# Reordering a launch and moving half of a normalisation to GpSimd, in a four-stage graph and expert kernel

## The edit

- `ln_finish` of group 0 runs on VectorE, right behind its statistics, and signals with `a_ln0`; GpSimd's batches are now (1), (2 to 4), (5 to 7).
- Groups 4 to 7 are normalised whole by GpSimd, 32 instructions of 128x128, behind its last batch; VectorE and ScalarE normalise groups 0 to 3 only. TensorE waits for the new semaphore `z_xn3` for these.
- The launch is reordered on all engines: normalisation, statistics, gates, products. The gate's bias (`z_bias`) is separated from the rest of the gate (`z_gate`).
- In the loop over `p`: VectorE's `begin` of half 0 stands ahead of `b1_norm` in turn 4; in turn 1 `b1_store` stands ahead of `a_sum`, and TensorE's `z_products` one product later.
- The second scatter of layer 2 lets its first four tiles go without a wait, and the others four tiles earlier.
- TensorE's `rank` and ScalarE's copies of it in the second half of layer 4 stand two tiles later.

```diff
-        LN_BATCHES = ((0, 1), (1, 4), (4, 8))
+        LN_BATCHES = ((1, 2), (2, 5), (5, 8))
+        LATE = NA // HALVES
 # GpSimd
             for first, end in LN_BATCHES:
                 pool.wait_ge(a_st, end)
                 ln_finish(8 * first, 8 * end, True, a_ln)
+            pool.wait_ge(a_ln, len(LN_BATCHES))
+            for g in range(LATE, NA):
+                for t in range(8 * g, 8 * g + 8):
+                    ins = pool.tensor_scalar(XN[:, t, :], X[:, t, :], MEAN[:, t:t + 1], RSTD[:, t:t + 1],
+                                             ALU.subtract, ALU.mult)
+                ins.then_inc(z_xn3, 1)
...
                     if (layer, half) == (0, 1):
-                        pool.wait_ge(b2_h, 1 + 5 * (t - NH) // 8)
+                        if t >= NH + 4:
+                            pool.wait_ge(b2_h, 1 + 5 * (t - NH - 4) // 8)
 # ScalarE
             z_norm(0)
             z_copy(0)
+            z_norm(1)
             z_tanh(0)
-            a_gated(0, 0, 16)
-            for g in range(1, 4):
-                z_norm(g)
-            for g in range(1, 4):
-                z_copy(g)
+            z_copy(1)
+            a_gated(0, 0, 8)
+            z_norm(2)
+            z_norm(3)
+            z_copy(2)
+            a_gated(0, 8, 16)
+            z_copy(3)
...
-            z_norm(4)
-            z_norm(5)
...
                     if c == 1:
                         b1_part_copy(2 * p)
-                        if p < 2:
-                            z_tanh(2 + p)
-                        if p == 0:
-                            z_norm(6)
-                            z_norm(7)
+                    if c == 2 and p < 2:
+                        z_tanh(2 + p)
...
-                if i == RANK_TILE:
+                if i == RANK_TILE + 2:
                     route_copies(1, rd, 1)
 # TensorE
             z_products(0)
             z_transposes(1)
+            z_products(1)
             z_transposes(2)
-            z_products(1)
             z_transposes(3)
...
-                if p == 1:
-                    pe.wait_ge(rb.st, b)
-                if p < 2:
+                if p == 0:
                     z_products(4 + b)
                     z_transposes(5 + b)
                 b1_up(b + 1, 0)
+                if p == 1:
+                    pe.wait_ge(rb.st, b)
+                    z_products(4 + b)
+                    z_transposes(5 + b)
...
-                if i == RANK_TILE:
+                if i == RANK_TILE + 2:
                     rank(1, rd, 1)
 # VectorE
             z_stats(0)
+            dve.wait_ge(a_st, 1)
+            ln_finish(0, 8)
+            dve.scalar_tensor_tensor(NMR[:, 0:8], MEAN[:, 0:8], -1.0, RSTD[:, 0:8], ALU.mult, ALU.mult).then_inc(a_ln0, 1)
             z_stats(1)
-            z_stats(2)
             z_norm(0)
-            for g in range(3, 6):
+            for g in range(2, 5):
                 z_stats(g)
+            z_norm(1)
+            z_stats(5)
             dve.wait_ge(wa_in, WA_ALL)
+            z_bias(0)
             z_gate(0)
             z_stats(6)
             z_stats(7)
-            for g in range(1, 4):
-                z_norm(g)
+            z_norm(2)
+            z_norm(3)
             a_bias(0)
             a_sum(0)
             a_finish(0)
+            z_bias(1)
+            z_gate(1)
...
             b1_norm(0)
-            z_norm(4)
-            z_norm(5)
-            z_gate(1)
             a_bias(1)
...
             for p in range(NA):
                 if p > 0:
                     b1_store(2 * p - 2)
+                if p == NA // HALVES:
+                    b1_store(2 * p - 1)
+                    in_b[0].begin()
                 if p == NA // HALVES + 1:
                     in_b[0].counts()
                     in_b[0].places()
                     in_b[0].rows(0)
                 if p + 1 < NA:
                     b1_norm(p + 1)
-                if p == NA // HALVES:
-                    b1_store(2 * p - 1)
-                    in_b[0].begin()
                 if p + 2 < NA:
                     a_bias(p + 2)
+                if p == 1:
+                    b1_store(2 * p - 1)
+                if p + 2 < NA:
                     a_sum(p + 2)
-                if p > 0 and p != NA // HALVES:
+                if p > 1 and p != NA // HALVES:
                     b1_store(2 * p - 1)
-                if p == 0:
-                    z_norm(6)
-                    z_norm(7)
+                if p < 2:
+                    z_bias(2 + p)
```

More of the change, by code:

```diff
@@ L204, in build @@
         a_rstd = sem("a_rstd_pool")
-        LN_BATCHES = ((0, 1), (1, 4), (4, 8))
+        LN_BATCHES = ((1, 2), (2, 5), (5, 8))
+        a_ln0 = sem("a_rstd_first")
+        z_xn3 = sem("z_normed_pool")
+        LATE = NA // HALVES
         GATE_BATCHES = ((0, 1), (1, 4), (4, 6), (6, 8))
@@ L682, in z_norm @@
             def z_norm(g):
-                act.wait_ge(a_ln, batch_of(g, LN_BATCHES) + 1)
+                if g == 0:
+                    act.wait_ge(a_ln0, 1)
+                else:
+                    act.wait_ge(a_ln, batch_of(g, LN_BATCHES) + 1)
                 for t in range(8 * g + 4, 8 * g + 8):
@@ L943, in z_transposes @@
                 for h in range(2):
-                    pe.wait_ge((z_xn, z_xn2)[h], g + 1)
+                    if g < LATE:
+                        pe.wait_ge((z_xn, z_xn2)[h], g + 1)
+                    else:
+                        pe.wait_ge(z_xn3, g - LATE + 1)
                     if g > 0:
@@ L961, in a_mix @@
                 xv = XN[:, 8 * g:8 * g + 8, :].rearrange("p (b c) d -> p b c d", c=MC)
-                pe.wait_ge(z_xn, g + 1)
-                pe.wait_ge(z_xn2, g + 1)
+                if g < LATE:
+                    pe.wait_ge(z_xn, g + 1)
+                    pe.wait_ge(z_xn2, g + 1)
+                else:
+                    pe.wait_ge(z_xn3, g - LATE + 1)
                 if g > 0:
@@ L1359, in z_norm, with z_bias @@
             def z_norm(g):
-                dve.wait_ge(a_ln, batch_of(g, LN_BATCHES) + 1)
+                if g > 0:
+                    dve.wait_ge(a_ln, batch_of(g, LN_BATCHES) + 1)
                 norm_tiles(8 * g, 8 * g + 4, z_xn)
-            def z_gate(i):
+            def z_bias(i):
                 first, end = GATE_BATCHES[i]
@@ L1369, in z_gate @@
                                   bcast(gb_sb[:, :, :], 1, n // MC), ALU.add).then_inc(z_zb, 1)
+            def z_gate(i):
+                first, end = GATE_BATCHES[i]
+                lo, hi = 8 * first, 8 * end
                 dve.wait_ge(z_th, i + 1)
```

## The computation

```python
# 1. gated graph layer (adj is used for both directions)
msg_in   = (adj @ xn + bias_in)  * sigmoid(xn @ gate_w_in  + gate_b_in)
msg_out  = (adj @ xn + bias_out) * sigmoid(xn @ gate_w_out + gate_b_out)
msg_loop = xn * sigmoid(xn @ loop_gate)
x = x + relu(msg_in + msg_out + msg_loop)
# 2. top-1 of 8 experts, shared hidden layer
H = gelu(layernorm(x) @ W1 + b1)                  # 128 -> 512
probs = softmax(H @ Wg + bg); e = argmax(probs)
x = x + probs[e] * (H @ Wd[e] + bd[e])
# 3. two graph convolutions, then LSTMs over windows of 1, 2, 3 and 4 nodes
h = relu(adj @ (xn @ Wg0 + bg0)); h = relu(adj @ (h @ Wg1 + bg1))
x = x + lstm_windows(h)
# 4. top-2 of 8 experts, each with its own silu(x @ w1) * (x @ w3) @ w2
x = x + moe(layernorm(x))
```

## Baseline

| what | value |
|---|---|
| median of three runs | 1270.89 us (1268.64 to 1271.48) |
| the profiled execution | 1268.92 us, span 1267.2 us, granted clock 0.929 |
| TensorE, VectorE, ScalarE, GpSimd busy | 84%, 46%, 43%, 38% of the span |
| TensorE busy from 20 to 30 us, from 80 to 90 us, from 200 to 220 us | 4.2 of 10, 7.5 of 10, 4.1 of 20 us |
| VectorE busy from 30 to 40 us, from 160 to 180 us | 9.8 of 10, 18.9 of 20 us |
| TensorE clock granted, 10 to 20 us, 30 to 50 us, 50 to 70 us | 1.00, 0.50, 1.00 |
| one tile normalised (128x128) on VectorE, on ScalarE | 0.27 us, 0.40 us |
| one 128x128 select on GpSimd at the start | 0.29 us |

### Its profile

The page is one execution under the profiler, slowest core; times in us unless marked ns, Lnnn a source line. Parts: engine busy times, 40 slices in busy tenths (PEclk is TensorE's granted clock), DMA queues, the critical chain, the costliest instruction groups (busy, mean ns, idle before and its releaser), DMA issues.

```text
span 1267.2 us, 18108 instructions
## 1 busy us (share of the span) xinstructions
PE 1069.1 (84%) x5652; PEld 762.2 (60%) x5653; DVE 584.3 (46%) x1692; ACT 543.9 (43%) x1006; POOL 475.9 (38%) x787
## 2 busy tenths in 40 slices
PE   4878982788988989999899898888687999888992
PEld 2635331366766754564585355348677888888892
DVE  5755691320116435554665653344264333333454
ACT  3655760423432257665546654556332222222220
POOL 5111266063062331000121056524525666666652
PEclk9778986798999899999999999999899999999996
DMA  9920001023232210000000021124345766659676
GB/s 289 370 113 1 1 21 63 9 78 89 70 99 63 78 27 15 1 1 1 0 1 1 0 81 43 41 74 129 120 139 162 236 207 211 235 188 350 229 214 229
DMA packets 100885, 135.55 MB, mean 107 GB/s; under 512 B 12434, under 2 KB 69570, under 8 KB 99906
## 3 DMA queue, kind: packets, MB, share of 16 engines
q1 hardware_dynamic: 88002, 108.00, 26.7%
q0 software_dynamic: 12800, 26.50, 6.3%
HBM read 88.81 MB, written 45.65 MB: 106 GB/s over the span
## 4 chain that ended last, share of the span: by engine, by line
PE 63%; DVE 14%; another core or an unknown queue 7%; issue 6%; ACT 5%; POOL 3%; DMA 1%; DVEq 0%; POOLq 0%; ACTq 0%; SPq 0%
PE bank L1227 13%; PE bank L1253 12%; PE bank L1234 8%; PE bank L1263 7%; PE bank L1114 4%; PE bank L998 3%; PE bank L1147 3%; DVE sb_R L1894 2%; PE bank L1023 2%; PE bank L1175 2%; POOL sorted_in L618 1%; PE bank L956 1%; PE bank L1164 1%; PE bank L967 1%
## 5 line engine op out<-in xcount | busy, mean ns | idle before, releaser
L1227 PE MATMUL bank<-sb_R,sb_wih_sb 128*128 128x512 f32 (+2 forms) x504 | 202.2, 551 | 16.0 <-ACT sb_R L869 5.8
L869 ACT ACTIVATE sb_R<-bank,sb_lb_sb 128x512 f32<-128x512 f32 (+2 forms) x252 | 151.9, 634 | 91.3 <-PE bank L1234 73.9
L1894 DVE TENSOR_TENSOR sb_R<-sb_R,bank 114x384 f32<-114x384 f32 x144 | 79.7, 554 | 223.8 <-PE bank L1263 144.7
L641 POOL DMA_INDIRECT expert_out<-sb_R,sb_slot_row x144 | 141.6, 984 | 104.3 <-DVE sb_R L1852 34.9
L903 ACT ACTIVATE sb_R<-bank 114x384 f32<-114x384 f32 x144 | 68.8, 490 | 234.2 <-PE bank L1253 128.5
L1227 PEld LDWEIGHTS bank<-sb_R,sb_wih_sb 128*128 128x128 f32 x504 | 95.9, 192 | 115.4 <-issue 80.5
L1263 PE MATMUL bank<-sb_BIG,sb_R 114*128 x864 | 122.7, 278 | 0.8 <-DVE sb_R L1852 0.5
L1253 PE MATMUL bank<-sb_xt,sb_BIG 128*114 128x128 f32 x864 | 109.6, 278 | 15.1 <-DVE sb_R L1894 12.0
L577 POOL TENSOR_TENSOR sb_ln_p<-sb_ST 128x8 f32<-128x8 f32 (+2 forms) x17 | 3.8, 222 | 298.7 <-DVE sb_ST L1458 187.4
L1253 PEld LDWEIGHTS bank<-sb_xt,sb_BIG 128*114 128x114 f32 x864 | 101.0, 181 | 18.7 <-issue 17.4
L1234 PE MATMUL bank<-sb_R,sb_whh_sb 128*128 128x512 f32 (+2 forms) x288 | 111.1, 529 | 0.0
(11 more groups left out here) (277 smaller groups left out, 1722.6 us busy)
## 6 DMA issues: line engine op xcount, KB each, us to landing
sb_BIG<-up_t SPq DMA_DIRECT2D x72, 342.0 KB
sb_wih_sb<-up_t SPq DMA_DIRECT2D x36, 342.0 KB
sb_whh_sb<-up_t SPq DMA_DIRECT2D x36, 342.0 KB
sb_XS<-expert_in SPq DMA_DIRECT2D x18, 528.0 KB
expert_in<-sb_R SPq DMA_DIRECT2D x18, 512.0 KB, 6.0
sb_R<-expert_out SPq DMA_DIRECT2D x7, 1024.0 KB, 7.0
sorted_in<-sb_R SPq DMA_DIRECT2D x9, 512.0 KB, 5.7
sb_XS<-sorted_in SPq DMA_DIRECT2D x18, 256.0 KB
```

Source lines behind the costliest of these rows:

```text
L641: pool.indirect_dma_start(out=expert_out, out_offset=bass.IndirectOffsetOnAxis(ap=slot_row[:, i:i + 1], axis=0), in_=yd[i // 8 % RING][:, ...
L869: act.activation(gb[s][k][:, 0:c], bank[4 * s + k][:, 0:c], funcs[k], bias=lb_sb[:, (p - 1) * GATES + k:(p - 1) * GATES + k + 1]).then_inc ...
L1227: mm = pe.matmul(bank[4 * s + k][:, 0:c].rearrange("p (w b) -> p w b", b=GH), wih_sb[:, p - 1, k * P:(k + 1) * P], xin, start=True, stop=( ...
L1894: dve.tensor_tensor(hm[j % 2][0:HC, :], sl[j % 2][0:HC, :], bank[3 + 2 * (j % 2)][0:HC, 0:KU * P], ALU.mult).then_inc(d2_m, 1)
```

## Expected

VectorE sets the pace up to the first scatter; behind it the stall is fixed, so earlier gains move everything. Gains of 8 us there, carried as 6, plus 3.5 us from the last ranks, gave 1261 us, range 1251 to 1270.

## Timing with the edit

New time over old: 0.9847, so faster.

The changed kernel took 1250.96 us (median of 8 runs, 1248.22 to 1254.3), the kernel before 1269.97 us (8 runs). The ratio is 0.9847, 95% interval 0.9834 to 0.986: faster by 1.5%, 19 us.

The account below looks back on a forecast made before the run.

Parts of the forecast that it names:

- The launch: From the first statistics to TensorE's start: VectorE finishes in about 2.9 us, so TensorE starts about 2 us earlier.
- the last ranks: Near the end, TensorE's 3.9 us wait for the mask goes; nearly all reaches the end: 3.5 us.
- the scores: Middle, VectorE's wait from 144.6 to 150.4 us: half-0 scores and keys, 3.2 us of work, fill it: 3 us.
- the normalisation moved to GpSimd: Groups 4 to 7: 16 tiles leave VectorE and 16 leave ScalarE; about 3 us reach the chain.
- these 8 as 6: By the first scatter: 8 us together, 6 carried, because the launch also waits for loads and TensorE's lower clock.
- its four earlier tiles: Second scatter: its four tiles going earlier bring nothing that could be priced.
- the price of a tile: GpSimd's normalisation: its 128x128 select took 0.29 us, so 32 tiles should cost it 10 to 16 us.
- The way to the slower side: GpSimd tiles of 1 us or more delay its statistics finish, scatter idle begins earlier in program: 1276 us; slower 0.09.

## Review

### Why the prediction was right in direction and half the size

**The main cause.** The larger part of the 19 us came from three places where TensorE waited and the change moved one thing past another. (1) In turn 1 TensorE waited 2.4 us for VectorE to read block 1's logits, then did 16 gate products at a granted clock of 0.50 in 3.58 us, and the next hidden product stood behind all of it. With the logits read one step earlier and that hidden product put first, and nothing else changed, the kernel before became 6.1 us faster and the wait was gone; with this order alone put back, the changed kernel lost 8.0 us. In the changed kernel itself a wait of 2.1 us is left there. (2) TensorE waited 3.9 us for the mask of the last ranks; with the ranks alone put back the kernel lost 4.1 us. (3) TensorE waited 3.6 us for the rows of the second scatter; with its four tiles alone put back, it lost 3.6 us. The three make about 14 to 16 us. The intervals of (2) and (3) touch that of the change, but with both and the scores of half 0 put back at once the kernel lost 10.4 us, clear of the intervals, and that is the sum of the waits of 3.9 and 3.6 us and of (4), the 2.9 us that the scores in VectorE's idle time are worth by the traces. (5) The launch, the order of the first 50 us, put the second statistics of group 1 5.6 us earlier; how much of that reaches the end is not shown.

**The steps that failed.** The prediction added up the launch (2 us), the normalisation moved to GpSimd (3), the scores (3), carried these 8 as 6, and added the last ranks (3.5): 9.5 us in all. It had no term at all for the order of turn 1, which is in its own list of changes and whose wait of 2.4 us stood in the trace of the kernel before: that order measured 6.1 us alone. It put the second scatter at nothing, since its four earlier tiles "bring nothing that I can price". The row for the price was there: 3.6 us of TensorE waiting for the load of the sorted rows, between 236 and 345 us. These two, some 10 us, are the size of what the forecast of 1261 us lacked against 1250.96; the other misses, below, largely cancel each other.

**The part that gives the change its name is a cost.** The prediction counted the move of groups 4 to 7 to GpSimd as a gain of about 3 us, in a gap where GpSimd had nothing to do, with 10 to 16 us for its 32 tiles, scaled from a 128x128 select of 0.29 us. At that price the tiles, which start at 36.4 us, would have ended before the statistics of group 1 were there at 53.9 us. They took 27.3 us (median of one 0.79 us), and GpSimd's next task, the statistics finish on which VectorE's normalisation of group 1 waits, stood ready for 9.9 us behind them. With the tiles given back to VectorE and ScalarE the first scatter started 9.4 us earlier; with the finish put between the tiles it started 8.9 us earlier. In whole time these kernels took 3.9 and 2.0 us less than the changed one, differences that the intervals do not tell from nothing. The failed step is the price of a tile, read from another operation. The way to the slower side that the prediction named (tiles of 1 us and a late finish) did happen in its first half, and was outweighed.

**Up to the first scatter the sum was near by luck.** It said 8 us and carried 6; 9.1 came. The launch was counted at 2 us and brought 5.6 at group 1's statistics: 2.6 from VectorE's finish, 3.0 from the rest, mainly the new order, which the sum left out. The tiles were counted at +3 and cost about 9. The order of turn 1, not in the sum, moved the first scatter by 3.9 us in the changed kernel and by 7.8 us in the kernel before. The scores were counted at 3 us and brought 2.9. These pieces overlap and do not add up to the 9.1.

**The last ranks were right.** Counted: 3.5 us of a 3.9 us wait. Measured: 4.1 us when put back, with intervals that touch.

**What stays open.** Behind the first scatter the two profiles differ by 10.9 us; the mask and the second scatter explain 7.5. The rest lies within what this stretch does from kernel to kernel: in six kernels whose program there is the same, the time from the first scatter's first issue to the last row home's is 1060.3 to 1074.1 us, and the changed kernel has the shortest of them. Its profiled run is also 2.0 us below its median. Why the 9 us that the two GpSimd experiments won ahead of the first scatter shrink to 2 to 4 us of time is shown only in part. In the kernel with the tiles given back, 9.0 of the 9.4 us are still there when layer 4's first row is home. Then 3.0 us go before the scatter that follows the last ranks: VectorE stands still for 11.4 us in one place, where it stood for 8.4 us in the changed kernel, both times with a releaser that the profile calls remote. Another 2.5 us go among the last rows. What sets these idle times is open.

### What to carry to other kernels

Work given to an idle engine is also put into its queue: look for the next thing that others wait for from that engine, and put it between the pieces, not behind them. Read the waits of the bottleneck engine one by one, the short ones too: a wait of 2.4 us, with slow matmuls behind it and an independent product queued after them, was worth 6 us, and the cure was to swap two items on each of two engines. Price an operation by a row of the same operation and shape, or carry a factor of three in the range.

### What the runs showed of the hardware

- GpSimd needs 0.79 us (median of 32) for a 128x128 subtract-and-multiply, VectorE 0.27 us: 2.9 times. The Trainium skill (GPSIMD Engine Reference, Key points) has VectorE about twice as fast for elementwise work; the trace shows a wider gap at this small shape.
- GpSimd slows down or stands still beside some instructions of VectorE. Timeline of the changed kernel:

```profile
27.10 2.41 POOL L586 TENSOR_TENSOR sb_ln_p<-sb_ln_p 128x24 f32<-128x24 f32 x1
27.23 2.19 DVE L1403 SCALAR_TENSOR_TENSOR sb_R<-sb_bias_sb,sb_R,sb_XS 128x128 f32<-128x128 f32 x8
29.59 0.23 POOL L587 TENSOR_TENSOR sb_ln_p<-sb_ln_p 128x24 f32<-128x24 f32 x1
```

  An operation of 0.2 us takes 2.41, for as long as VectorE runs eight instructions that read two tensors from SBUF. The Trainium skill (GPSIMD Engine Reference, Key points) says that GpSimd shares its SBUF interfaces with VectorE and contends with instructions that have two SBUF inputs; this row agrees. The longest of the 32 tiles took 1.84 us.
- TensorE's clock fell behind a short idle time: 16 gate products took 3.58 us behind a wait of 2.39 us, at a granted clock of 0.50, and 1.86 us at 1.00 where that wait was gone. Not every such wait was followed by the fall: with the finish of group 1 put between GpSimd's tiles TensorE waited 1.62 us at the same place, and its clock stayed at 1.00.
